# Embedding and attention merged into one block: the first sequence starts among the last embedding tiles

### What is the reference?

```python
# embedding: three gathered rows of 512, one product, RMS norm
concat = jnp.concatenate([uni[ids], ngram[hash2(ids)], ngram[hash3(ids)]], axis=-1)   # 4096 x 1536
out = concat @ W + b
h = out * jax.lax.rsqrt(jnp.mean(out * out, -1, keepdims=True) + 1e-6) * norm_w       # 4096 x 512
# attention: 32 heads of 16, 8 key and value heads, rotary, causal
x = layernorm(h)
q, k, v = x @ wq.T, x @ wk.T, x @ wv.T
q, k = rope(q), rope(k)
a = softmax(mask(q @ k.T * 0.25)) @ v
h = h + a @ wo.T
# feed-forward with ternary weights and 8-bit activations
h = h + bitlinear(sigmoid(bitlinear(ln(h), w_gate)) * bitlinear(ln(h), w_up), w_down)
```

### Which lines change?

The two stages become one block. Each engine's program is: `ahead` functions of attention handed to the embedding loop, which calls them in its last tiles, then attention's `main`. NT is 32, so the calls fall in tiles 27 to 31. The transfers that attention needs (sequence 0 of h, the four weights, and now cos, sin and pick) are issued at tile 24 (AHEAD) and not at tile 28. The statistics are finished in two parts, tiles 0 to 27 during tiles 28 and 29, tiles 28 to 31 after the last. Buffers are laid out anew so that what is written ahead overlaps only what embedding no longer reads. Sequence 0 is turned into PSUM banks 0 and 1 and its values go to bank 5.

```diff
@@ embedding, each engine's it(t, ...) @@
+                if isinstance(t, int) and t == AHEAD:          # sync, first in it
+                    for dst, d in attend_in:
+                        sp.dma_start(dst, d).then_inc(ahead_in, 16)
+                if isinstance(t, int) and t > AHEAD:
+                    ahead(t)
...
                     turn(t + 1, u + 1, r + (u + 1) // U)         # tensor
+                if isinstance(t, int) and t > AHEAD:
+                    ahead(t)
                 product(t, u)
...
                     root(t - 1, u + 1)                           # scalar
+                if isinstance(t, int) and t > AHEAD:
+                    ahead(t)
+                if isinstance(t, int) and t == NT - U:
+                    deviation(0)
                 square(t, u)
...
+                if isinstance(t, int) and t == NT - U:           # vector, after lo(t + 1) and norm(t - 1)
+                    variance(0)
+                if isinstance(t, int) and t == NT - U + 1:
+                    inverse(0)
+                if isinstance(t, int) and t > AHEAD:
+                    ahead(t)
                 add_bias(t, u)
@@ attention, sync @@
+            def ahead(t):
+                if t == NT - 2:
+                    sp.wait_ge(xn_set, QT)
+                    load_h(1)
+                if t == NT - 1:
+                    sp.wait_ge(xn_set, 2 * QT)
+                    load_h(2)
+                    sp.wait_ge(*embedded["turned_in"])
+                    fixed_queries(0)
+                    out_parts(0, 0)
+                    sp.wait_ge(*embedded["products"])
+                    fixed_keys(0)
             def start():
-                sp.wait_ge(xn_set, QT)
-                load_h(1)
-                fixed_rows(0)
-                sp.wait_ge(xn_set, 2 * QT)
-                load_h(2)
-                fixed_rows(1)
-                out_parts(0, 0)
                 in_stacks(0, 0, 0)
                 in_stacks(0, 0, 1)
+                fixed_queries(1)
+                fixed_keys(1)
...
@@ attention, scalar @@
+            def ahead(t):
+                if t == NT - 5:
+                    act.wait_ge(ahead_in, 16 * inputs)
+                    act.wait_ge(*embedded["quantised"])
+                    high(0)
+                if t == NT - 4:
+                    high(1)
+                    high(2)
+                if t == NT - 2:
+                    x_high(0)
+                if t == NT - 1:
+                    project(0)
+                    raw_values(0)
+                    x_high(1)
+                    for k in range(2):
+                        for u in range(NU):
+                            part(0, u, k)
@@ attention, tensor @@
+            def ahead(t):
+                if t == NT - 2:
+                    pe.wait_ge(*embedded["turned_30"])
+                    turn_x(0)
+                if t == NT - 1:
+                    pe.wait_ge(wlo_set, 1)
+                    project(0)
+                    pe.wait_ge(*embedded["turned_in"])
+                    pe.wait_ge(wlo_set, 3)
+                    for q in range(QT):
+                        project_values(0, q)
+                    turn_x(1)
@@ attention, vector @@
+            def ahead(t):
+                if t == NT - 4:
...
+                    low(0)
+                if t == NT - 3:
+                    dve.wait_ge(*embedded["stat"])
+                    dve.wait_ge(ahead_in, 16 * inputs)
+                    for q in range(QT):
+                        normed(0, q)
+                    low(1)
+                    low(2)
+                if t == NT - 2:
+                    x_low(0)
+                    dve.wait_ge(xT_ps, 1)
+                    dve.wait_ge(h_in, 16)
+                    for q in range(QT):
+                        normed(1, q)
+                if t == NT - 1:
...
+                    for u in range(NU):
+                        swap_pairs(0, u)
+                        times_cosine(dve, u).then_inc(cosd, 1)
+                        if u > 0:
+                            dve.wait_ge(cosd, u)
+                            rotated(0, u - 1)
+                    dve.wait_ge(cosd, NU)
+                    rotated(0, NU - 1)
+                    x_low(1)
+                    for u in range(NU):
+                        dve.wait_ge(p0_set, u + 1)
+                        less_part(dve, u, 0).then_inc(r1_set, 1)
```

More of the change, by code:

```diff
@@ L64, in __call__, with embed_stage @@
         self.eng.wait_ge(self.sem, self.base + self.n)
-def embed_stage(nc, ids_d, uni_d, ngram_d, w_d, b_d, nw_d, raw_d, idf, h_d, stat1, sw, sums_d, wq_d, stage, attend_in):
+def embed_stage(nc, sem, ids_d, uni_d, ngram_d, w_d, b_d, nw_d, raw_d, idf, h_d, stat1, sw, sums_d, wq_d, stage, attend_in, ahead_in):
     U = 4
     NM, PIECES = 3, 4
+    AHEAD = NT - 2 * U
+    HALVES = (slice(0, NT - U), slice(NT - U, NT))
     NI = NT // U
@@ L81, in embed_stage @@
         sb = lambda n, s, d: ctx.enter_context(nc.sbuf_tensor(n, s, d))
-        sem = lambda n: ctx.enter_context(nc.semaphore(n))
+        wst = stage[:, 0:KC * D].rearrange("p (k n) -> p k n", k=KC)
+        whi = sb("e_whi", [P, KC, D], F32R)
+        y = sb("e_y", [P, 2, D], F32)
+        bias, nw = sb("e_bias", [P, D], F32), sb("e_nw", [P, D], F32)
+        mvs = sb("e_mvs", [P, NT, 2], F32)
+        raw = sb("e_raw", [P, PIECES, FF], F32)
+        junk = sb("e_abs", [P, FF], BF16)
+        below = sb("e_below", [P, 2, FF], BF16)
+        qo = sb("e_qo", [P, 2, FF], BF16)
+        X = sb("e_X", [P, U, KC * P], F32)
         ids = sb("e_ids", [P, 3, NT], I32)
@@ L87, in embed_stage @@
         rows = sb("e_rows", [P, NT, 3], I32)
+        wlo = sb("e_wlo", [P, KC, D], F32R)
+        xhi, xlo = sb("e_xhi", [P, 2, KC, P], F32R), sb("e_xlo", [P, 2, KC, P], F32R)
+        h = sb("e_h", [P, 4, D], F32)
+        sq = sb("e_sq", [P, D], F32)
         now = sb("e_now", [P, U, 3], I32)
[L89 to L94, removed]
         asum, msum = sb("e_asum", [P, PIECES], F32), sb("e_msum", [P, 1], F32)
@@ L97, in embed_stage @@
         half = sb("e_half", [P, 2], F32)
[L98 to L103, removed]
         ss = sb("e_ss", [P, 2, 4], F32)
@@ L117, in embed_stage @@
         stored = [sem(f"e_stored{k}") for k in range(4)]
-        mv_set, rt_set = sem("e_mv_set"), sem("e_rt_set")
+        mv_set, rt_set, stat_set, stat_link = sem("e_mv_set"), sem("e_rt_set"), sem("e_stat_set"), sem("e_stat_link")
         link_sem, hash_sem = sem("e_link"), sem("e_hash")
@@ L153, in last, with sync @@
             return isinstance(m, int) and m == NM - 1
-        @block.sync
-        def _(sp):
+        def sync(sp, ahead):
             for k in range(4):
@@ L191, in it, with gpsimd @@
                         load(m + 1, k)
-                if isinstance(t, int) and t == NT - U:
-                    for dst, d in attend_in:
-                        sp.dma_start(dst, d).then_inc(ahead_in, 16)
             schedule(sp, it)
[L197 to L204, removed]
+        def gpsimd(pool, ahead):
             def fetch(u, c, index):
@@ L231, in _, with tensor @@
             schedule(pool, it)
-        @block.tensor
-        def _(pe):
+        def tensor(pe, ahead):
             def turn(t, u, rnd):
@@ L264, in it, with scalar @@
                     turn(t + 1, u + 1, r + (u + 1) // U)
+                if isinstance(t, int) and t > AHEAD:
+                    ahead(t)
                 product(t, u)
             schedule(pe, it)
-        @block.scalar
-        def _(act):
+        def scalar(act, ahead):
             def hi(t, u):
@@ L312, in it, with deviation, vector @@
                     magnitudes(m + 1, j - PIECES)
+            def deviation(k):
+                act.wait_ge(mv_set, k + 1)
+                act.activation(stat1[:, 0, HALVES[k]], stat1[:, 1, HALVES[k]], ACT.Sqrt).then_inc(rt_set, 1)
             schedule(act, it)
             root(NT - 1, U - 1)
[L316 to L320, removed]
+            deviation(1)
+        def vector(dve, ahead):
             dve.sem_inc(quant_done, 2)
@@ L432, in it, with variance, inverse @@
                     quantise(m, k)
-                add_bias(t, u)
+                if isinstance(t, int) and t == NT - U:
[4 more added lines that the diff above has]
+                    ahead(t)
+                add_bias(t, u)
+            def variance(k):
+                dve.tensor_scalar(stat1[:, 1, HALVES[k]], mvs[:, HALVES[k], 1], LN_EPS, None, ALU.add).then_inc(mv_set, 1)
+            def inverse(k):
+                link, r = Link(dve, stat_link, k), HALVES[k]
+                dve.wait_ge(rt_set, k + 1)
+                link(dve.reciprocal(stat1[:, 0, r], stat1[:, 0, r]))
+                dve.scalar_tensor_tensor(stat1[:, 1, r], mvs[:, r, 0], -1.0, stat1[:, 0, r], ALU.mult, ALU.mult)\
+                    .then_inc(stat_set, 1)
+                dve.wait_ge(stat_set, k + 1)
             schedule(dve, it)
             norm(NT - 1, U - 1, Link(dve, link_sem, PER * (NT - 1)), NI - 1)
```

(215 more changed lines are left out.)

20 lines of the change are left out of this document (4 added, 16 removed).

### What did one profiled run look like?

How to read it: one execution, slowest core, us unless ns; L and a number is a source line. 1 busy time by engine, 2 the same in 40 slices (tenths; PEclk the granted TensorE clock), 3 DMA queues, 4 the chain that set the end, 5 groups by cost and what they waited for, 6 DMA issues and landing times. The chain is left out here.

```text
span 1357.7 us, 25956 instructions
## 1 busy us (share of the span) xinstructions
PE 1225.1 (90%) x8288; PEld 823.4 (61%) x8288; DVE 1020.0 (75%) x1964; ACT 720.9 (53%) x1186; POOL 526.7 (39%) x685
## 2 busy tenths in 40 slices
PE   4999999999658899999999999988669999999997
PEld 4887877788556677777767676654334444444443
DVE  4457475585556898898888898888458888888884
ACT  3523324222225666666666666665527666666664
POOL 6433332230155777777777777773300000000000
PEclk9999999999777999999999999998879999999998
DMA  7756756543286887777777677664145555555553
GB/s 221 264 100 232 139 173 231 96 155 133 87 148 115 162 178 177 147 140 142 122 130 140 137 138 139 126 123 79 54 132 132 133 139 140 142 127 135 139 136 86
DMA packets 193933, 192.41 MB, mean 142 GB/s; under 512 B 105213, under 2 KB 139133, under 8 KB 192183
## 3 DMA queue, kind: packets, MB, share of 16 engines
q1 hardware_dynamic: 183354, 163.52, 51.4%
q0 software_dynamic: 7680, 25.17, 8.3%
q10 hardware_dynamic: 2832, 2.89, 1.1%
HBM read 121.00 MB, written 48.76 MB: 125 GB/s over the span
## 5 line engine op out<-in xcount | busy, mean ns | idle before, releaser
L750 ACT ACTIVATE stage<-a_ps 128x1024 f32<-128x1024 f32 (+1 forms) x256 | 195.0, 823 | 20.9 <-PE a_ps L928 18.6
L659 POOL TENSOR_SCALAR_AFFINE_SELECT stage<-stage 128x512 f32<-128x512 f32 x256 | 159.1, 644 | 37.7 <-ACT stage L750 34.2
L1046 DVE TENSOR_REDUCE a_mx<-a_ps 128x4 f32<-128x1024 f32 x128 | 155.3, 1213 | 3.3 <-PE a_ps L914 3.1
L1349 PE MATMUL f_psG<-wgq,f_xq 128*128 128x512 bf16 x512 | 133.3, 383 | 17.0 <-DMA f_xq<-f_xb 12.8
L1355 PE MATMUL f_psU<-wuq,f_xq 128*128 128x512 bf16 x512 | 132.3, 381 | 0.0
L1367 PE MATMUL f_psD<-f_wdq,f_hq 128*128 128x512 bf16 x512 | 118.3, 385 | 5.8 <-DMA f_hq<-f_hs 5.8
L288 ACT ACTIVATE e_sq<-e_y 128x512 f32<-128x512 f32 x32 | 20.2, 632 | 189.9 <-DVE e_y L374 189.9
L1412 DVE SCALAR_TENSOR_TENSOR f_hh<-f_th,f_psU 128x512 f32<-128x512 f32 x128 | 87.4, 683 | 44.4 <-ACT f_th L1327 34.9
L256 PE MATMUL e_psY<-e_whi,e_xhi 128*128 128x512 f32 x384 | 107.4, 402 | 13.5 <-DVE e_xlo L369 13.5
L1303 ACT ACTIVATE f_h<-f_hh,f_sc 128x1024 f16<-128x1024 f32 x64 | 73.0, 1142 | 84.1 <-DVE f_sc L1460 84.1
L369 DVE TENSOR_TENSOR e_xlo<-e_psT,e_xhi 128x512 fp32r<-128x512 f32 x96 | 60.4, 684 | 64.3 <-ACT e_xhi L277 64.3
(11 more groups left out here) (154 smaller groups left out, 2686.1 us busy)
## 6 DMA issues: line engine op xcount, KB each, us to landing
a_Q<-pq_scratch SPq DMA_DIRECT2D x192, 128.0 KB
e_raw<-in_w_ffn SPq DMA_DIRECT2D x12, 1024.0 KB, 8.1
pq_scratch<-a_parts SPq DMA_DIRECT2D x32, 384.0 KB, 2.6
a_K<-pk_scratch SPq DMA_DIRECT2D x192, 48.0 KB
h_scratch<-e_h SPq DMA_DIRECT2D x32, 256.0 KB, 2.8
hb<-h_scratch SPq DMA_DIRECT2D x16, 512.0 KB, 7.8
stage<-h_scratch SPq DMA_DIRECT2D x16, 512.0 KB, 8.4
h_scratch<-stage SPq DMA_DIRECT2D x16, 512.0 KB, 7.3
```

The costliest lines, as they stand in the source:

```text
L659: pool.affine_select(out=v, in_=v, compare_op=ALU.is_ge, fill=0.0, base=0, pattern=[[0, REP], [1, P]], channel_multiplier=-1).then_inc(cau ...
L750: act.activation(PR[:, g % 3, first * 2 * S:(first + n) * 2 * S], bank(TB + first, n), ACT.Exp, scale=HD ** -0.5).then_inc(exp_set, 1)
L1046: dve.reduce_max(mx[:, 1, REP * g:REP * (g + 1)], bank(SB + 1, 2).rearrange("p (h k) -> p h k", h=REP), axis=AX.X)\
L1349: m = pe.matmul(psG[:, n % 2, :], xq[:, u, k, :], wgq[:, k, n * D:(n + 1) * D], start=(k == 0), stop=(k == KD - 1))
```

### How long did it take before?

| | |
|---|---|
| median of three executions | 1355.03 us |
| profiled execution, its own time / span in the trace | 1359.47 us / 1357.7 us |
| TensorE busy (matmul) over the span | 1225.1 us (90%) |
| VectorE, ScalarE, GpSimd busy | 1020.0, 720.9, 526.7 us |
| last embedding matmul ends | about 346.2 us |
| first scores matmul of attention begins | 392.45 us |
| TensorE busy / granted clock, 320 to 330 us | 10.00 us / 1.00 |
| the same, 350 to 360 us | 3.74 us / 0.50 |
| the same, 380 to 390 us | 2.26 us / 0.86 |
| the same, 392 to 426 us (34 us) | 24.61 us / 0.62 |
| the same, 460 to 493 us (33 us, a steady iteration) | 32.14 us / 1.00 |

### What was expected?

The prediction took a chain of waits, not an engine, to set the time where the change acts. Scores 19.5 us earlier, 1.5 us given back: 1355.0 - 19.5 + 1.5 = 1337 us, range 1331 to 1342.

### Faster or slower?

The edit saved 0.64% of the run time.

The changed kernel takes 1347.41 us (four executions, 1344.80 to 1347.94), the kernel before 1355.47 us beside it (1354.22 to 1356.92). The ratio is 0.9936, with a 95% interval from 0.9919 to 0.9954: 8 us faster, where 18 were forecast, and outside the range of the prediction.

The account below looks back on a forecast made before the run.

Parts of the forecast that it names:

- the scores follow 11.4 us later as before: Sequence 0's stack transfers to first scores: 11.4 us unchanged, from about 361.5 us to near 373 us.
- The front of the chain: Start of the dependent work between last embedding matmul and first scores (46 us), to run under products of tiles 28 to 31.
- 10.8 us of attention's work: TensorE's turn, projection, values and second turn among the last embedding tiles: 1.1 + 6.8 + 1.8 + 1.1 us at full clock.
- the strongest way to a slower kernel: Tiles 28 to 31: load stalls and delayed gathers idle TensorE, half clock, about 1358 us; chance of slower 0.03.
- Storing the last h tile ahead of the stacks: End of embedding: tile stored at about 360 us, holding the stacks back little.
- The low part of the output weights: VectorE, attention iteration 1: 2.47 us of work moved out of an earlier gap, counted as 1.5 us given back.
- later iterations are unchanged: Attention iterations after iteration 1: unchanged, so the gain of 19.5 us less 1.5 us reaches the end.
- The opening sum: Last embedding matmul to first scores: 46 us, some 20 us of TensorE work, the rest waiting.
- the two waits named: Before first scores: 7.57 us for statistics, block's end and first normed rows; 10.19 us for stacked queries and keys.
- the rivals: Experiments' other accounts of slow stacks: bytes just ahead slow them anywhere, or the last h tile's store holds them; no chances given.

### Why was the prediction wrong: the stacks queued behind 29 rows on one DMA engine?

**The main cause.** The change was forecast to bring the first scores forward by 19.5 us and brought them forward by 11.3, since the read of the stacked queries and keys (the stacks), expected to take 11.4 us as before, took 22.7 us. The change moved the issue of the 29 mask rows of the keys from 27 us ahead of the stacks to 2.4 us ahead of them. Those 29 rows run one packet after another, 14.3 us long, on one DMA engine, and every later transfer has its share for that engine queued behind them. In the trace 15 of the 16 shares of the last tile of h landed by 360.0 us and the last at 374.6, behind the rows. The last share of the stacks that the first scores need landed at 381.06 us, and the scores began at 381.11. That h tile took 16.6 us to land, and 2.2 us when the same rows were sent as 16 and 13. With that split alone the kernel took 1331.5 us against 1352.3 for the kernel before beside it (ratio 0.984 instead of 0.994), and the scores came 10.3 us after the first stack transfer. The forecast was missed by 10.4 us; by the ratios the split brought 12.7 us.

**The step that failed.** The prediction carried a duration over ("the scores follow 11.4 us later as before") although the change alters what is queued just ahead of those transfers. The diff showed the mask rows going between the parts (the queries and keys written to device memory) and the stacks; the prediction gave them no term at all, and never asked how many engines carry them. In the trace of the kernel before, the rows of the two sequences were in flight from 356.7 to 366.9 and from 369.4 to 376.3 us, without any wait attached to them, because the last packet was through 4.7 us before the first stack transfer. A hidden transfer says little about what it costs beside others.

**What was right.** The front of the chain moved under the last embedding tiles. The last embedding product ended at 355.1 us instead of 346.2, where 357 was forecast, and embedding itself had run 1.9 us faster up to its last turn: 10.8 us of attention's work stand in front of it, as counted. TensorE was busy without a gap from 310 to 355 us, at full granted clock (1.00). The first stack transfer left at 358.41 us; 361.5 was forecast, and 1.9 us of the difference, and of the 11.3 us at the scores, are that luck. TensorE did not stall among tiles 28 to 31: the load of sequence 1 held VectorE for 1.65 us, hidden under a product, so the strongest way to a slower kernel, TensorE idle and at half clock there, didn't occur. (Its price was too low: 10.8 us and two products of 8.2 us each, twice as long, would add 27 us and give about 1364 us, and not 1358.) Storing the last h tile ahead of the stacks was forecast to hold them back little, and the trace agrees: with the store moved behind them TensorE waited 17.9 us instead of 17.8, though the time, 3 us lower by the ratio and within the noise, leaves a cost of a few us open.

**Smaller terms.** The low part of the output weights, moved to iteration 1, was priced at 1.5 us and cost 2.2 us (the lead of the new kernel over the old fell from 11.5 to 9.3 us there). The forecast that later iterations are unchanged was off too, and the other way: each was about 0.12 us shorter and the last 0.65 us, so the lead was back at 11.4 us in iteration 15, and 11.7 us in the feed-forward stage. By iteration 15 the cost and the recovery cancel, and nothing of the 1.5 us that was to be given back is left. Why the iterations are shorter was not tried and stays open. The opening sum was loose as well: of the 46.2 us between the last embedding product and the first scores TensorE was busy 23.0 (20 were said), and the two waits named, 7.57 and 10.19 us, are 17.8 of the 23.3 us that it idled.

**Why the rivals fall.** More bytes ahead of the stacks can't be the reason: the same bytes at the same place in two transfers took the loss away. And in the kernel before, with only 29 rows moved to stand right ahead of the stacks, the gap from first stack transfer to scores grew by 9.1 us and the kernel became 9.4 us slower by the medians. The h tile stored just ahead of the stacks isn't the reason either: with it moved behind them the gap stayed at 22.9 us. Nor do the scores wait for the mask rows themselves, which had landed at 373.89 us.

### What carries over to other kernels?

When a transfer is moved next to others, count the engines that it runs on and not only its bytes: look in the trace whether its packets overlap, and cut a row count such as 29 into 16 and 13. A landing time depends on the queue and not only on the transfer; when the transfers ahead change, don't carry it over. An odd transfer that lands late (a tile of h in 16.6 us where the median is 2.5) while the DMA share has a hole points to one clogged engine.

### What did the runs show of the hardware that I had not expected?

- One transfer of 29 rows of 6144 B takes 0.24 us a packet when it is alone and about 0.5 us among others, and it holds up the stacks issued behind it, by 9 to 12 us here (three kernels: 22.7, 22.9 and 20.5 us from first stack transfer to scores, and 10.3 with the rows split in two). The Trainium skill, "DMA: Bandwidth & Descriptors", section "Why a DMA increments its semaphore by 16 and not by 1", gives the number of engines as the largest up to 16 that divides the slowest dimension of both sides. The trace agrees, with at most two of the 29 packets overlapping.
- One late share is enough to hold a transfer: 15 of the 16 shares of an h tile landed within 2.1 us of its issue, the last after 16.6 us.
- A clogged engine also slows the issue: six transfers took SyncE 6.34 us in the kernel after, and 2.77 us with the rows split in two.
- From about 366 to 370 us the DMA share of the kernel after fell to 0 to 4 tenths although transfers were still to be issued. The likely reading is that SyncE was held up and the other engines ran dry. With the rows split in two the share never fell so low during the stacks.
